# Graph attention on one core: ScalarE's copies and exps in turn instead of in pairs

## The edit

Before, ScalarE did both copies of a pair of tiles and then both exps, of the odd tile and of the one after it. After, each copy is followed by one exp, and that exp is of the tile one step back. The number of copies and exps is the same.

```diff
             def batch(b, first, last):
-                if first:
-                    exp(b, 0)
                 for k in range(1, BT, 2):
                     if k % UT == TAKE_AT and (not first or k >= TAKE_BACK * UT):
                         o_high(b, k // UT - TAKE_BACK)
-                    for j in (k - LAG, k + 1 - LAG):
-                        if not first or j >= 0:
-                            keep_half(b, j)
-                    exp(b, k)
-                    if not (last and k == BT - 1):
-                        exp(b, k + 1)
+                    for j in (k, k + 1):
+                        if not first or j >= LAG:
+                            keep_half(b, j - LAG)
+                        exp(b, j - 1)
```

## The program it belongs to

```python
h = jnp.maximum(_layernorm(x, axis=-1), 0.0)
q, k, v = (h @ Wq + bq), (h @ Wk + bk), (h @ Wv + bv)      # each reshaped to (b, n, 8, 64)
scores = jnp.einsum('bqhd,bkhd->bhqk', q, k) / jnp.sqrt(jnp.float32(HD))
scores = scores + (1.0 - adj)[None, None, :, :] * -1000000000.0
attn = jax.nn.softmax(scores, axis=-1)
out = jnp.einsum('bhqk,bkhd->bqhd', attn, v).reshape(b, n, d)
return x + out @ Wo + bo
```

## Baseline

| | before |
|---|---|
| time, median of 3 runs | 3974.69 us (3974.15 to 3975.63) |
| profiled execution: its own time | 3974.17 us |
| profiled execution: span | 3972.4 us |
| TensorE matmul (PE) busy | 3833.1 us (96%) |
| VectorE (DVE) busy | 2568.0 us (65%) |
| ScalarE (ACT) busy | 2169.6 us (55%) |
| GpSimd (POOL) busy | 1311.7 us (33%) |
| PE idle before the transposes, line 704 | 85.2 us, of it 80.1 "issue" |
| chain that ended last | PE 68% of the span, issue 2%, all others near 0% |

### One profiled run, no edit

The page is one execution under the profiler, slowest core; times in us unless marked ns, Lnnn a source line. Parts: engine busy times, 40 slices in busy tenths (PEclk is TensorE's granted clock), DMA queues, the critical chain, the costliest instruction groups (busy, mean ns, idle before and its releaser), DMA issues.

```text
span 3972.4 us, 85865 instructions
## 1 busy us (share of the span) xinstructions
PE 3833.1 (96%) x33280; PEld 2566.3 (65%) x33280; DVE 2568.0 (65%) x5117; ACT 2169.6 (55%) x3606; POOL 1311.7 (33%) x1158
## 2 busy tenths in 40 slices
PE   7999999999979999999999999999999999999998
PEld 6888888888855555555555555555555555555555
DVE  5343434444348777777777777777777777777775
ACT  3232322223237666666666666666666666666664
POOL 0000000000014444444444444444444444444443
PEclk9999999999989999999999999999999999999999
DMA  6544435354455555555555555555555555555552
GB/s 217 208 173 182 192 152 213 148 211 169 177 157 143 151 141 147 144 146 147 144 150 141 153 141 148 142 147 147 144 150 141 153 141 150 142 147 146 145 148 84
DMA packets 269662, 617.84 MB, mean 156 GB/s; under 512 B 28416, under 2 KB 28416, under 8 KB 269312
## 3 DMA queue, kind: packets, MB, share of 16 engines
q1 hardware_dynamic: 269312, 613.01, 50.8%
HBM read 411.57 MB, written 201.33 MB: 154 GB/s over the span
## 4 chain that ended last, share of the span: by engine, by line
PE 68%; issue 2%; DVE 0%; DMA 0%; SPq 0%; ACT 0%; DVEq 0%
PE o_ps L719 24%; PE s_ps L690 19%; PE t_ps L704 16%; PE y_ps L731 10%; DMA k_hl<-qk_scratch 0%; DVE pT L637 0%; DVE probs L626 0%; DVE xy L650 0%; SPq L490 0%; SPq L494 0%; ACT probs L580 0%; DVE oT_lo L644 0%; ACT oT_hi L595 0%; ACT pT L586 0%; DVE low L626 0%
## 5 line engine op out<-in xcount | busy, mean ns | idle before, releaser
L554 POOL TENSOR_SCALAR probs<-probs,recip 128x1024 f32<-128x1024 f32 x1024 | 1152.9, 1126 | 2628.0 <-DVE recip L632 2628.0
L626 DVE CUSTOM_DVE_ANT_0 probs<-s_ps,mask 128x1024 f32<-128x1024 f32 x1024 | 1245.7, 1216 | 75.4 <-PE s_ps L690 75.1
L580 ACT ACTIVATE probs<-probs,low 128x1024 f32<-128x1024 f32 x1024 | 1182.6, 1155 | 201.7 <-DVE low L626 187.8
L637 DVE COPY pT<-t_ps 128x512 f32<-128x512 f32 x1024 | 700.4, 684 | 546.1 <-PE t_ps L704 514.2
L704 PEld LDWEIGHTS t_ps<-ident,probs 64*128 64x128 f32 x16384 | 618.6, 139 | 638.9 <-issue 604.9
L586 ACT COPY pT<-t_ps 128x512 f32<-128x512 f32 x1024 | 594.8, 581 | 739.3 <-PE t_ps L704 739.3
L719 PE MATMUL o_ps<-pT,v_sb 128*64 128x512 f32 x4096 | 993.1, 606 | 0.9 <-DVE pT L637 0.9
L704 PE MATMUL t_ps<-ident,probs 64*128 64x64 f32 x16384 | 716.6, 227 | 85.2 <-issue 80.1
L690 PE MATMUL s_ps<-k_hl,q_hh 64*128 64x512 f32 x4096 | 684.6, 412 | 20.1 <-DMA k_hl<-qk_scratch 19.5
L719 PEld LDWEIGHTS o_ps<-pT,v_sb 128*64 128x64 f32 x4096 | 249.6, 136 | 365.7 <-issue 339.7
L297 DVE SCALAR_TENSOR_TENSOR lo_out<-qk_ps,bqk,hi_out 128x1024 fp32r<-128x1024 f32 x128 | 164.3, 1284 | 437.0 <-ACT hi_out L223 437.0
(11 more groups left out here) (58 smaller groups left out, 3866.3 us busy)
## 6 DMA issues: line engine op xcount, KB each, us to landing
k_hl<-qk_scratch SPq DMA_DIRECT2D x512, 256.0 KB, 4.4
qk_scratch<-hi_out SPq DMA_DIRECT2D x128, 512.0 KB, 2.6
qk_scratch<-lo_out SPq DMA_DIRECT2D x128, 512.0 KB, 2.6
q_hh<-qk_scratch SPq DMA_DIRECT2D x256, 256.0 KB, 4.0
q_ll<-qk_scratch SPq DMA_DIRECT2D x256, 256.0 KB, 4.2
v_sb<-v_scratch SPq DMA_DIRECT2D x128, 512.0 KB, 4.0
xs<-in_x SPq DMA_DIRECT2D x16, 2048.0 KB, 9.2
v_scratch<-v_out SPq DMA_DIRECT2D x16, 2048.0 KB, 13.6
```

What stands on the lines that cost most here:

```text
L554: nc.gpsimd.tensor_scalar(probs[:, j, :], probs[:, j, :], recip[:, j:j + 1], 1.0, ALU.mult, ALU.mult).then_inc(normed, 1)
L580: nc.scalar.activation(probs[:, j, :], probs[:, j, :], ACT.Exp, bias=low[:, j:j + 1], scale=-1.0, accum_out=total[:, j:j + 1]).then_inc(ex ...
L626: nc.vector.tensor_tensor_reduce(probs[:, j, :], s_ps[k % 2][:, :], mask[:, qt, :], 1.0, 3.0e38, ALU.add, ALU.min, low[:, j:j + 1]).then_i ...
L637: nc.vector.tensor_copy(pT[:, slot, hd, :, 2 * qt * HD:(2 * qt + 1) * HD], t_ps[0][:, :].rearrange("p (t n) -> p t n", t=T)).then_inc(kept ...
```

## Expected

The prediction took TensorE to bound the attention stage, with 76.7 us idle before the transposes. Keeping 6 us for remaining stalls, 3974.7 - 71 gave about 3904 us, 8 times in 10 between 3893 and 3930.

## On the chip

Change in run time: -3.5%.

| | before | after |
|---|---|---|
| time, median of 4 runs | 3974.55 us | 3836.75 us (3833.8 to 3839.53) |
| ratio after / before | | 0.9653, 95% interval 0.9636 to 0.967 |
| profiled execution: its own time, span | 3974.17, 3972.4 us | 3839.53, 3837.8 us |
| PE busy, whole span | 3833.1 us | 3776.0 us |
| PE idle before the transposes, whole span | 85.2 us | 7.6 us |

What follows compares the result with a forecast made beforehand.

Steps and rivals of the forecast that it cites:

- The transposes wait for ScalarE's late copy, though the profile names no releaser: Attention stage, line 704: 248 TensorE waits named "issue", 76.7 us in all, are for ScalarE's half-tile copy from t_ps.
- ScalarE is free when the next turn ends, for it does one copy and one exp, about 1.73 us: ScalarE after each turn: copy and exp take 1.73 us, while turns without a stall lie 2.0 to 2.5 us apart.
- The exp of the tile before need not wait for VectorE's minimum: ScalarE's exp: the earlier tile's scores have long been taken, so its wait for VectorE's minimum goes; no size given.
- The reciprocal in VectorE's queue comes later than the exp would end, so it does not wait: VectorE's reciprocal follows its own copy and a 1.2 us pass, so the same step's exp would end before it.
- The danger that the prediction named: Reciprocal waits every step, delaying VectorE's copies; each of 1024 turns waits 0.16 us: about 4062 us; chance of slower 0.05.
- Nearly all of the 76.7 us of idle time goes, 6 us kept for stalls that remain: 71 us gained, about 3904 us: TensorE's idle time before the attention stage's transposes nearly all goes, with little in its place: 3974.7 - 71 = about 3904 us.

## Review

### Why the prediction was right in its mechanism and wrong in its size

The main cause of the gain is that ScalarE's copy out of the transpose bank no longer comes late. Before, the copy stood behind a second exp, and in one step per unit of eight tiles behind the copy of o_ps too, and the next turn (the 16 transposes of the next tile into the same bank) waited for it: 248 waits in the stage before, one after. Measured from start to start of the work on TensorE, these late turns account for 134 us of the 134.6 us between the spans.

- **The transposes wait for ScalarE's late copy, though the profile names no releaser**: right. When late copies were put back into the changed kernel by two extra copies of 512 columns in one step per unit, the same wait "issue" came back, 122 times, and the time rose by 64.4 us.
- **ScalarE is free when the next turn ends, for it does one copy and one exp, about 1.73 us**: right; they took 1.74 us, and ScalarE now waits for the turn 868 times.
- **The exp of the tile before need not wait for VectorE's minimum**: right, and needed. Before, exps waited 171.5 us for it in the stage, after not at all. With copies and exps in turn but each exp of the step's own tile, exps waited 655.1 us for the minimum and the kernel took 4029.33 us.
- **The reciprocal in VectorE's queue comes later than the exp would end, so it does not wait**: right, 1.2 us in all. The danger that the prediction named, that this wait would make VectorE's copies late, was real: with the exps moved by one tile but left in pairs, reciprocals waited 567.8 us and the kernel took 4200.24 us.
- **Nearly all of the 76.7 us of idle time goes, 6 us kept for stalls that remain: 71 us gained, about 3904 us**: wrong in size; this is the step that failed. The gain was 137.8 us. The sum took the idle time that the profile shows before the transposes for the price of the late turns. It is only the visible part. A late turn cost its idle time and about 0.22 us more: 0.16 us of the wait lie under the record of the score matmuls ahead, which lasts 0.40 us where an unhindered turn starts 0.24 us after its start, and the turn itself took 0.06 us longer. Over the whole span these waits, two in each of 128 units before, went from 256 to 2, so this is 254 x 0.22 = 56 us, which stand in PE's busy time: it fell by 57.1 us at an equal number of matmuls, beside 77.6 us of idle time. The test of it: two copies added on ScalarE in one step per unit (512 and 128 columns), whose lateness all but fits under that record, cost 24.9 us while the transposes showed one wait of 0.3 us in the stage. The 6 us kept for late turns that remain were not needed either: 1.2 us of such waits are left in the stage.

What would have given the size beforehand stood in the trace of before: the starts. From the last score matmuls to the first work behind the turn it took 0.82 us where the turn came in time (2515.18 to 2516.00), and 1.44 us in the fifth step of a unit (2519.63 to 2521.07). The difference of 0.62 us is the price of that late turn.

The Trainium skill, "Perfetto Trace Analysis", section Identifying the Most-Contended Engine, says that matmul busy share is no good measure of how close TensorE is to its limit, "because pipelined PE instructions look smaller in the trace". The trace agrees that it is none: busy time fell by 57.1 us with 33280 matmuls in both kernels. But here busy time erred the other way than by that reason: it was too large, as part of each wait lay under a record. The Trainium skill, "TensorE: Matmul & The Clock Gate", section Step-by-step: what each phase is for, says that the drain of one matmul overlaps the fill of the next, and that an isolated one cannot hide its drain. The starts here agree in kind: records of 0.40 us, followed by the next start after 0.24 us when nothing waits. No run shows that the 0.16 us between the two are the drain.

### What to carry to other kernels

Price a wait of TensorE from start to start against a neighbouring step without a wait, not by the idle time shown: here the idle time was 77.6 us of 134.7 us, and a short wait showed none at all. How much lies hidden depends on what stands ahead: 0.16 us behind the score matmuls, 0.07 us behind the products of pT and v (with copies and exps in turn but the exps not moved, a turn 0.27 us late showed 0.20 us). Where two engines each take half of a tile out of a single buffer, look at each engine's queue for what stands ahead of its copy. In this kernel one exp whose input was already there was harmless, since copy and exp together (1.74 us) fit between two turns (2.0 us or more); an exp that waited for a third engine was not, nor were two operations in a row. Two halves of a reorder can each make the kernel slower and together faster: copies and exps in turn without the move by one tile took 4029.33 us, and the move with the exps left in pairs 4200.24 us, 54.8 and 225.7 us more than the kernel before. So test them one by one before calling either the cause.

### What the runs showed of the hardware that was not expected

Sixteen transposes of 64x64 behind scores took 0.58 us until the next work started when they followed at once, and 0.64 us when they had been held back, whatever the length of the wait (they started 0.36 to 0.80 us after the score matmuls, by medians, in the kernel before and the two with added copies). What had happened one turn earlier counted too: in the two kernels with one half of the change, turns that followed the scores at once took 0.61 to 0.64 us where the turn before had been held back, though that one itself had taken 0.49 to 0.50 us instead of 0.52 us. What lies behind these few hundredths is open. The wait named "issue" on TensorE was in this kernel a real wait for another engine: it went when the copies came in time, and came back with them late. The profile does name such a wait when it is for VectorE's copy (331 times in the kernel with the move alone), so a wait without a releaser is no sign that nothing is waited for.
